# Second attention: first and second scores of two heads on two halves of the rows of TensorE

**Profile.** One profiled execution on the slowest core, in us unless ns is written; L12 is line 12 of the kernel. 1 busy time (PEld: TensorE's weight loads), 2 busy tenths in 40 slices (PEclk: granted clock), 3 DMA queues, 4 the chain that ended last, 5 costly groups with the idle time before them and its releaser, 6 DMA issues.

```text
span 713.7 us, 11635 instructions
## 1 busy us (share of the span) xinstructions
PE 674.2 (94%) x4232; PEld 495.6 (69%) x4232; DVE 542.4 (76%) x948; ACT 454.8 (64%) x909; POOL 206.7 (29%) x233
## 2 busy tenths in 40 slices
PE   7999999999999999999999999998979898999796
PEld 4788888788888888888888888786634443333225
DVE  6588888798987788887889993868577787787303
ACT  2687676787776878766877871647332365666673
POOL 4233121351322233213221126735173411212120
PEclk9999999999999999999999999999998999999999
DMA  5200102100101101100000106206998000000001
GB/s 192 93 1 1 30 17 53 61 2 15 28 4 52 62 1 31 16 16 0 2 16 16 16 17 178 59 1 147 209 204 150 2 1 2 1 3 1 1 1 60
DMA packets 18712, 31.45 MB, mean 44 GB/s; under 512 B 4392, under 2 KB 9512, under 8 KB 18528
## 3 DMA queue, kind: packets, MB, share of 16 engines
q1 hardware_dynamic: 18224, 28.35, 16.4%
q0 software_dynamic: 432, 2.36, 1.6%
HBM read 28.72 MB, written 4.24 MB: 46 GB/s over the span
## 4 chain that ended last, share of the span: by engine, by line
PE 78%; DVE 10%; ACT 4%; issue 3%; POOL 3%; DMA 2%; SPq 1%; POOLq 0%; DVEq 0%; ACTq 0%
PE ps L1494 67%; PE ps L1611 10%; DVE low L1381 3%; POOL xhid L873 2%; ACT pt L1116 1%; DMA qs<-rows 1%; DVE xhid L1439 1%; DVE xn L1163 1%; ACT prob L1008 1%; DVE stats L1145 1%; DVE acc L1305 1%; SPq L731 1%; DMA acc<-x 1%; PE ps L1780 0%; PE ps L1509 0%
## 5 line engine op out<-in xcount | busy, mean ns | idle before, releaser
L1022 ACT ACTIVATE pth<-ps 128x512 fp32r<-128x512 f32 x144 | 84.2, 599 | 53.4 <-PE ps L1611 39.5
L788 POOL CAST oh<-on 128x512 fp32r<-128x512 f32 x32 | 26.2, 818 | 291.9 <-DVE on L1282 184.5
L1381 DVE TENSOR_REDUCE low<-ps 128x1 f32<-128x512 f32 (+3 forms) x192 | 95.8, 550 | 19.1 <-PE ps L1494 18.9
L1266 DVE TENSOR_TENSOR ptl<-ps,pth 128x512 fp32r<-128x512 f32 x144 | 96.7, 684 | 16.0 <-ACT pth L1022 15.6
L1116 ACT ACTIVATE pt<-ps 128x512 f32<-128x512 f32 (+3 forms) x192 | 81.4, 496 | 42.9 <-PE ps L1494 42.1
L1255 DVE TENSOR_REDUCE nmin<-ps 128x1 f32<-128x640 f32 (+6 forms) x88 | 89.8, 1022 | 18.2 <-PE ps L1494 17.5
L1008 ACT ACTIVATE prob<-ps,nmin 128x128 f32<-128x128 f32 (+7 forms) x128 | 94.2, 746 | 12.7 <-DVE nmin L1255 12.5
L1194 DVE COPY_PREDICATED w<-from_on,lut_sb 128x544 f32<-128x544 int16 x120 | 98.5, 857 | 0.1
L981 ACT ACTIVATE from_on<-idxb,below 128x544 bf16<-128x544 bf16 x120 | 85.1, 746 | 0.7 <-DVE w L1194 0.7
L1611 PE MATMUL ps<-ident,prob 128*128 128x128 f32 x576 | 82.0, 273 | 0.0
L1611 PEld LDWEIGHTS ps<-ident,prob 128*128 128x128 f32 x576 | 66.5, 141 | 8.1 <-DVE ptl L1266 0.4
(11 more groups left out here) (220 smaller groups left out, 1529.3 us busy)
## 6 DMA issues: line engine op xcount, KB each, us to landing
rbc<-sums SPq DMA_DIRECT2D x16, 256.0 KB, 3.8
qs<-scratch SPq DMA_DIRECT2D x24, 128.0 KB, 9.7
ks<-scratch SPq DMA_DIRECT2D x24, 128.0 KB, 11.2
wq_st<-wqk SPq DMA_DIRECT2D x4, 640.0 KB, 5.9
idx_st<-idx SPq DMA_DIRECT2D x4, 544.0 KB, 4.5
wo_st<-wo SPq DMA_DIRECT2D x4, 512.0 KB, 3.6
share<-shares SPq DMA_DIRECT2D x4, 512.0 KB, 7.6
acc<-x SPq DMA_DIRECT2D x2, 512.0 KB, 4.5
```

What stands on the lines that cost most here:

```text
L788: pool.tensor_copy(oh[:, u % 2, :], on[:]).then_inc(osplit, 1)
L1022: act.activation(pth[:, b % PT_RING, :], src, ACT.Copy).then_inc(tr_h, 1)
L1266: dve.tensor_tensor(ptl[:, b % PT_RING, :], ps[:, T_BANK + ENTRY_NO[key] % 2, :], f32(pth[:, b % PT_RING, :]), ALU.subtract).then_inc(tr_l, 1)
L1381: dve.tensor_reduce(dst, ps[:, bank:bank + -(-width // BANK), :].rearrange("p b n -> p (b n)")[:, 0:width], AX_X, ALU.min).then_inc(a_min, 1)
```

**Timings so far.**

| what | value |
| --- | --- |
| median of 3 launches | 718.82 us (713.83 to 720.78) |
| the profiled launch | 715.46 us, its span 713.7 us |
| PE (TensorE matmul) busy | 674.2 us, 94% of the span |
| DVE (VectorE) busy | 542.4 us, 76% |
| ACT (ScalarE) busy | 454.8 us, 64% |
| POOL (GpSimd) busy | 206.7 us, 29% |
| chain that ended last | PE 78%, DVE 10%, ACT 4%, issue 3%, POOL 3%, DMA 2%, SPq 1% |

**Task.**

```python
xn = _layernorm(x)
x = x + attn0(xn) + ghost_ffn(xn)            # first layer
xn = _layernorm(x)
# second layer, attention
q, k, v = split_heads(xn @ w_q), split_heads(xn @ w_k), split_heads(xn @ w_v)   # 16 heads of 16
scores = einsum('bhqd,bhkd->bhqk', q, k) / sqrt(16)
scores = where(causal, scores, -inf)
probs  = softmax(scores, axis=-1)
attn   = einsum('bhqk,bhkd->bhqd', probs, v).reshape(b, s, 256) @ w_o
# second layer, mixture of 8 experts (2 taken) with a shared one
return x + attn + shared_out + routed
```

**Patch.**

- q and k are cut into two parts H and L in fp32r instead of three in bf16. Three products (HH, HL, LH) make 48 rows; with the three rows of the extremes that is 51, and the stack of a head is filled with zeros (in `qs`) and ones (in `ks`) to 64 rows.
- Even heads lie on rows 0 to 63 of the array, odd heads on rows 64 to 127. Second scores are issued for two units (an even and an odd head) in a row, first scores for two entries in a row, each into a bank of its own, and the masks of a couple behind both.
- Where two heads' first scores fit a bank (128 or 256 keys), they share one entry, one mask and one reduction: 40 entries for a group instead of 48.
- The middle parts (one ScalarE copy and one VectorE subtraction for each of 8 chunks) are gone. Memsets of the two stacks come in on GpSimd. The extremes of a group go by six DMAs instead of three.

```diff
-TERMS = ("HH", "HM", "MH", "HL", "LH", "MM")
+TERMS = ("HH", "HL", "LH")
+PARTS = "HL"
 SPLIT = 3
-KS = len(TERMS) * HD1
+MINIMA_AT = len(TERMS) * HD1
+SIDES = 2
+SIDE_AT = P // SIDES
...
-        qs = rs.tile("qs", [KS + SPLIT, H1, T], BF16)
-        ks = rs.tile("ks", [KS + SPLIT, H1, T], BF16)
+        qs = rs.tile("qs", [P, H1 // SIDES, T], F32R)
+        ks = rs.tile("ks", [P, H1 // SIDES, T], F32R)
...
-        PASS = [(n, c) for n in range(ITEMS) for c in range(len(key_chunks(n // HG)))]
+        def entry_heads(n, c):
+            return (0, 2) if 2 * entry_width(n, c) <= BANK else (0,)
+        PASS = [(i * HG + h, c) for i in range(TT) for c in range(len(key_chunks(i)))
+                for h in range(HG // len(entry_heads(i * HG, c)))]
...
                 for n in range(SPLIT):
-                    sp.dma_start(qs[KS + n:KS + n + 1, g * HG:(g + 1) * HG, :],
-                                 rows[n * HG:(n + 1) * HG, :]).then_inc(a_dma, 16)
+                    for odd in range(SIDES):
+                        at = odd * SIDE_AT + MINIMA_AT + n
+                        sp.dma_start(f32(qs[at:at + 1, g * (HG // SIDES):(g + 1) * (HG // SIDES), :]),
+                                     f32(rows[n * HG + odd:(n + 1) * HG:SIDES, :])).then_inc(a_dma, 16)
...
-            pool.memset(ks[KS:KS + SPLIT, :, :], 1.0).then_inc(s_ones, 1)
+            pool.memset(f32(qs[:, 0:H1 // SIDES // 2, :]), 0.0).then_inc(s_pad, 1)
+            pool.memset(f32(ks[:]), 1.0).then_inc(s_pad, 1)
...
+            pool.memset(f32(qs[:, H1 // SIDES // 2:, :]), 0.0).then_inc(s_pad, 1)
...
-                dve.scalar_tensor_tensor(out=diff[:, c % 2, :], in0=ps[:, chunk1_bank(at), :], scalar=scale,
-                                         in1=parts["H"][:, mt, half_cols(half)],
-                                         op0=ALU.mult, op1=ALU.subtract).then_inc(p1_diff, 1)
+                dve.scalar_tensor_tensor(out=parts["L"][:, mt, half_cols(half)], in0=ps[:, chunk1_bank(at), :],
+                                         scalar=scale, in1=f32(parts["H"][:, mt, half_cols(half)]),
+                                         op0=ALU.mult, op1=ALU.subtract).then_inc(p1_parts, 1)
...
-                ins = mm(ps[:, bank, 0:m], qs[0:KS, h, i * P:(i + 1) * P], ks[0:KS, h, k0:k0 + m], True, not last)
-                if last:
-                    ins = mm(ps[:, bank, m - P:m], identb[:], maskb[:], False, True)
+                last, heads = is_masked(n, c), entry_heads(n, c)
+                for k, of in enumerate(heads):
+                    r, m_ = stack_rows(h + of), (h + of) // SIDES
+                    ins = mm(ps[:, bank, k * m:(k + 1) * m], qs[r, m_, i * P:(i + 1) * P],
+                             ks[r, m_, k0:k0 + m], k == 0, not last and of == heads[-1])
...
+            def two_first_passes(ta, tb):
+
+                for t in (ta, tb):
+                    bank_open(t)
+                    ins = first_products(*t[1:], turn_bank(t))
+                    if not is_masked(*t[2:]):
+                        ins.then_inc(a_sc, 1)
+                if is_masked(*ta[2:]):
+                    first_mask(*ta[2:], turn_bank(ta)).then_inc(a_sc, 1)
+                    first_mask(*tb[2:], turn_bank(tb)).then_inc(a_sc, 1)
...
-                mm(ps[:, n % AHEAD, 0:q1 - q0], ks[:, g * HG + h, j * P:(j + 1) * P],
-                   qs[:, g * HG + h, q0:q1], True, True).then_inc(b_s, 1)
+                r, m_ = stack_rows(h), (g * HG + h) // SIDES
+                mm(ps[:, n % AHEAD, 0:q1 - q0], ks[r, m_, j * P:(j + 1) * P],
+                   qs[r, m_, q0:q1], True, True).then_inc(b_s, 1)
...
                     pe.wait_ge(b_e, n + 1)
-                    if n + AHEAD < G1 * NU:
-                        scores(n + AHEAD)
-                    for t in turns_beside(g, u):
-                        turn(t)
+                    if n % SIDES == 0 and n + SIDES < G1 * NU:
+                        for next_ in range(n + SIDES, n + 2 * SIDES):
+                            scores(next_)
+                    if u % SIDES == 0:
+                        turns(turns_beside(g, u) + turns_beside(g, u + 1))
```

More of the change, by code:

```diff
@@ L242, in two_layers @@
         parted = Region(keep.at)
-        part_q = {c: parted.tile("part_q" + c, [P, KT, T], BF16) for c in "HML"}
-        part_k = {c: parted.tile("part_k" + c, [P, KT, T], BF16) for c in "HML"}
+        part_q = {"H": parted.tile("part_qH", [P, KT, T], F32R)}
+        part_k = {"H": parted.tile("part_kH", [P, KT, T], F32R)}
         staged = Region(keep.at)
@@ L247, in two_layers @@
         sh_st = staged.tile("sh_st", [P, 3, 2 * D], F32)
-        rest_at = max(looked.at, parted.at, staged.at)
+        r1 = Region(keep.at)
+        vg = r1.tile("vg", [P, 2, TT, HG, 32], F32)
+        att_at = r1.at
+        att = r1.tile("att", [P, TT, D], F32)
+        ot = r1.tile("ot", [P, T], F32)
+        rows = r1.tile("rows", [SPLIT * HG, T], F32R)
+        rden = r1.tile("rden", [P, TT, HG], F32)
+        rest_at = max(looked.at, parted.at, staged.at, r1.at)
         ra = Region(rest_at)
@@ L306, in two_layers @@
         rs = Region(rest_at)
[L308 to L309 removed]
+        qs = rs.tile("qs", [P, H1 // SIDES, T], F32R)
+        small_at = Region(rs.at - 2 * KT * T * SIZE[F32R])
+        part_q["L"] = small_at.tile("part_qL", [P, KT, T], F32R)
+        part_k["L"] = small_at.tile("part_kL", [P, KT, T], F32R)
+        ks = rs.tile("ks", [P, H1 // SIDES, T], F32R)
         assert rs.at <= rm.at
@@ L371, in two_layers @@
         s_xb, s_res = sem("s_xb"), sem("s_res")
-        p1, p1_h, p1_diff, p1_mid, p1_parts = (
-            sem(n) for n in ("p1", "p1_h", "p1_diff", "p1_mid", "p1_parts"))
+        p1, p1_h, p1_parts = (sem(n) for n in ("p1", "p1_h", "p1_parts"))
         s_stack = [sem(f"s_stack{g}") for g in range(G1)]
@@ L400, in two_layers, with stack_rows @@
         shares = nc.dram_tensor("shares", (E, T), BF16, kind="Internal").ap()
-        scratch = nc.dram_tensor("scratch", (2, SPLIT, D, T), BF16, kind="Internal").ap()
-        STACK_DMAS = 2 * len(TERMS)
+        scratch = nc.dram_tensor("scratch", (2, len(PARTS), D, T), F32, kind="Internal").ap()
+        STACK_DMAS = 2 * len(TERMS) * SIDES
+        SCRATCH_DMAS = 2 * len(PARTS)
+        def stack_rows(h):
+            return slice(h % SIDES * SIDE_AT, (h % SIDES + 1) * SIDE_AT)
         CHUNKS = [x_ for half in range(HALVES) for x_ in [("k", half)] + [("q", h, half) for h in range(HG)]] + [
@@ L472, in pass_units @@
             unit = [FIXED_COST + query_cols(*QUADS[u // HG])[1] - query_cols(*QUADS[u // HG])[0] for u in range(NU)] * G1
-            entry = [FIXED_COST + key_chunks(n // HG)[c][1] for n, c in PASS]
+            entry = [FIXED_COST + len(entry_heads(n, c)) * entry_width(n, c) for n, c in PASS]
             at = {}
@@ L476, in pass_units @@
                 u, end = PASS_ENDS[g - 1], PASS_ENDS[g]
-                for k in range(len(PASS)):
+                for k in range(0, len(PASS), SIDES):
                     while sum(entry[:k + 1]) * sum(unit[PASS_ENDS[g - 1]:end]) > sum(entry) * sum(unit[PASS_ENDS[g - 1]:u + 1]):
                         u += 1
-                    at.setdefault(u, []).append(("P", g, *PASS[k]))
+                    at.setdefault(u, []).extend(("P", g, *entry_) for entry_ in PASS[k:k + SIDES])
             return at
@@ L520, in first_pass_places @@
         def first_pass_places():
-            width = [key_chunks(n // HG)[c][1] for n, c in PASS]
+            width = [len(entry_heads(n, c)) * entry_width(n, c) for n, c in PASS]
             place, room, k = {}, 0, 0
@@ L526, in first_pass_places @@
                 place[p] = []
-                while k < len(PASS) and sum(width[:k + 1]) * sum(ROOM.values()) <= room * sum(width):
-                    place[p].append(k)
-                    k += 1
+                while k < len(PASS) and sum(width[:k + SIDES]) * sum(ROOM.values()) <= room * sum(width):
+                    place[p].extend(range(k, k + SIDES))
+                    k += SIDES
             return place
@@ L629, in chunk1_bank @@
             return BANKS1[c]
[L631 to L634, removed]
         LAST_PART = [[QK1.index((s, mt, HALVES - 1)) for mt in range(KT)] for s in "qk"]
@@ L691, in to_scratch @@
                     sp.wait_ge(p1_parts, LAST_PART[side][mt] + 1)
-                    for n, part in enumerate("HML"):
+                    for n, part in enumerate(PARTS):
                         sp.dma_start(scratch[side, n, mt * P:(mt + 1) * P, :],
-                                     parts[part][:, mt, :]).then_inc(s_scratch[mt], 16)
+                                     f32(parts[part][:, mt, :])).then_inc(s_scratch[mt], 16)
             def to_stack(g):
@@ L699, in to_stack @@
                     for i, term_ in enumerate(TERMS):
-                        rows_ = scratch[side, "HML".index(term_[side]), g * HG * HD1:(g + 1) * HG * HD1, :]
```

(86 more changed lines are left out.)

44 lines of the change are left out of this document (10 added, 34 removed).

**Predicted.** TensorE was taken to bound the second attention before the change, VectorE after it. The terms -13.5 - 3 - 1.5 + 7.5 = -10.5 us gave about 709 us from the median of 718.8, range 698 to 722.

**Outcome.** Change in run time: +5.4%.

The changed kernel takes 753.63 us (median of 4 launches, 750.10 to 760.62) against 719.13 us before in the same comparison: a ratio of 1.0537, with a 95% interval of 1.0479 to 1.0595. It is slower by 34.5 us. The profiled launch of the changed kernel has a span of 753.2 us, 39.5 us more than before.

A forecast was written before the change was run, and what follows sets the result against it.

The forecast's parts named there:

- 13.5 us gained in three groups: Second attention, first three groups: about 29.5 us expected for a group, a gain of 4.5 us in each.
- 3 us in the last: Second attention, last group: no first scores, shared by TensorE and ScalarE; expected to gain 3 us.
- If the matmuls of an even and an odd head overlap: Second attention, first and second scores: each kind saves up to 4 us of a group, 6.5 us allowed in all.
- VectorE bounds, 29.5 us for a group: Second attention: TensorE needs about 24 us of a group, VectorE still about 26; VectorE bounds, group about 29.5 us.
- Scores only two ahead: Second attention: with three banks in the ring and this shallower lookahead, a group takes about 29.5 us, not 26.
- Three more issues cost 7.5 us: DMA of the extremes at group starts: 1.7 to 2 us more before each of four groups, 7.5 us.
- Group 0 gains 1.5 us: Group 0's first scores, run beside the experts, were expected to gain 1.5 us.
- The lighter cut of q and k: Cutting q and k into fewer parts was said to lie off the path and gain nothing.
- The way to the other side: fp32r matmuls on two row halves don't overlap, or lose it to weight loads: about 726 us; slower by over 1%: 0.18.

**Why the prediction was wrong.**

I forecast 709 us, faster by 10 us, from four terms: 13.5 us gained in three groups, 3 us in the last, 1.5 us beside the experts, 7.5 us lost to more DMAs. The change made the kernel slower by 34.5 us.

**What failed first: a term that wasn't in the sum, TensorE's clock.** The prediction took the pitch of a matmul at full speed for granted and asked only how many there are and whether they overlap. But the change moves the scores from 96 and 99 rows of the array to 64, and in the changed kernel the granted clock fell to 0.50 (1.2 GHz) in stretches of 7 to 14 us of each group. The lower clock is the main cause of the loss. That the rows bring it down is shown by one run: the kernel before, with nothing altered but that its scores are multiplied over 64 rows, slowed by 5.4% (interval 4.9 to 6.0%), and its mean clock went from about 0.99 to about 0.94. And the changed kernel with its score matmuls kept from overlapping took 825.4 us at a clock near 0.86 on 64 rows, and 755.7 us at a clock near 0.98 on 128.

How much is that in the changed kernel itself? The clock stands at 1.00 or at 0.50, so a mean clock c over a span T means 2 x (1 - c) x T at half speed: 69 us in the profiled launch, 11 us before. Over its four executions, from 748.2 us at 0.964 (54 us at half speed) to 758.6 us at 0.948 (79 us), each microsecond at half speed cost 0.42 us. For the 58 us more than before that is 24 us of the 39.5 between the two spans; if all of it fell on the path, 29 us. In the kernel before on 64 rows the same sum gives 86 to 95 us at half speed in the counted launches, against about 15 in the kernel before beside it: some 76 us more at half speed for 39 us more time, so there the clock is the whole loss.

Not all of the changed kernel's half-speed time is due to the rows. It is 67 us in the mean of its four executions; with the same six DMAs and waits but all 128 rows driven it was 35 us, and in the kernel before with six DMAs 28 us. So about 32 us go with the 64 rows and some 20 us more than before with the longer waits and what is around them. These are estimates: no run kept the overlap and freed the clock. That the 64-row run of the kernel before lost as much as the whole change is a coincidence of size, since its clock was lower (0.94 against 0.955) and it had none of the other losses.

The Trainium skill, page "TensorE: Matmul & The Clock Gate", Part 1, says the gate is set by how busy TensorE has been recently. The falls behind the waits for the DMA agree with that. The profiled launch of the kernel before on 64 rows, a long one of 790.1 us, does not: its clock stood at 0.50 for 170 us while TensorE was busy for 169.72 of them, if busy is read from the profile's PE row. Here the measurement decides.

**"If the matmuls of an even and an odd head overlap": right in kind, too large in size.** I allowed 6.5 us of a group. At full clock two matmuls of 512 columns went from 0.43 to 0.33 us as a couple, two of 256 from 0.25 to 0.19 us, and two of 128 did not gain (0.12 to 0.14 us). With 12 couples of 512 and 4 of each smaller width in each kind of score, that is about 3 us of a group. So this term was sized about twice too large. An fp32r pair takes 0.55 us without overlap, more than the 0.43 us of a bf16 one, so the overlap first has to make that good. The weight load in fp32r, 202 ns on all rows in place of 97, is the likely reason; that was not tried alone. The overlap itself, measured from that, is a factor of 1.67 for two tiles. The Trainium skill, same page, Part 3, lists 3.07 times for four row tiles; that agrees in kind, and no run here has four.

**"VectorE bounds, 29.5 us for a group": wrong.** VectorE's work came out as forecast (29.55, 26.74 and 22.85 us busy), but the groups took 45, 43 and 40 us. VectorE became idler, not the bound: TensorE, at half speed for a part of each group and waiting for longer at its start, fed it late.

**"Scores only two ahead" as a part of that bound: real, but not the loss.** TensorE's waits for ScalarE rose from 1.8 to 10.8 us in three groups. Putting the second scores back to one at a time and three ahead brought them to 0.9 us, and the kernel took 763.0 us, 9 us more; that edit also gives up the overlap of the second scores, and its clock was lower (0.931 to 0.946).

**"Three more issues cost 7.5 us": right in kind, a little small.** Six DMAs in the kernel before cost 9.4 us. The wait at a start rose from 1.4 to 3.2 us in the mean there, which is the term as forecast, and to 3.7 us in the changed kernel; a part of the cost came through the clock behind the longer wait (mean 0.981, against 0.985 to 0.992). Two DMAs instead of six in the changed kernel gave 6.2 us back.

**"Group 0 gains 1.5 us": wrong sign in the profiled launches.** The first second score starts at 575.0 us instead of 568.9. Of these 6.1 us, 4.4 were there before the first issue of a DMA of extremes (569.87 against 565.44), and 2.6 of them already at the issue of the DMA that stores the experts' shares (517.12 against 514.56). Just ahead of that, TensorE ran at a clock of 0.50 from 509.5 to 516.3 us, in the last matmuls of the shared expert and the first of the routed ones, which are the same in both kernels; a window of the changed kernel, then one of the kernel before:

```profile
510.00:520.00 10.00, 9.13 (x46) 5.09 (x45) 3.63 (x8) 2.80 (x4) 6.64 (x5) 0.68 1.04 157
500.00:520.00 20.00, 18.41 (x119) 13.12 (x118) 12.03 (x24) 6.87 (x11) 3.19 (x4) 1.00 0.91 189
```

Why the clock fell there is open. The copies of q and k, which are fp32 now, are not enough to make the start late: the changed kernel with a matmul of constants behind each couple has the same copies, its clock did not fall there in the profiled launch, and its first issue for the extremes came at 564.82 us. So a part of this lateness belongs to the launch that was profiled. The lighter cut of q and k gave nothing, as forecast, so far as the start of the second attention shows it.

**The way to the other side** that I named, no overlap and 726 us, named the wrong mechanism: the overlap came, and the clock went.

What stays open: the parts are not additive, since each wait also moves the clock. Between the two spans of 713.7 and 753.2 us I can put down about 24 us to the clock; the longer waits at the starts are 2.3 us each and the late start 4.4 us, a part of which is the clock's again. How the remainder divides between weight loads in fp32r, the waits for ScalarE and the gain of the overlap is not settled. Other numbers of rows than 64, 96 to 99, and 128 were not run. In the run of the kernel before on 64 rows the values also differ (fewer products, no extremes), as they do in the runs of the changed kernel on 64 and on 128 rows without overlap, and values were not varied by themselves. Why fewer rows bring the clock down is open too.

**What to carry to other kernels.**

Before splitting the array's rows for two small matmuls at a time, look at how the clock does: a stage at PEclk 1.00 with TensorE 90% busy has two things to lose, and here the clock was the larger. A cheap probe is to run the old kernel with its operands sliced to the new number of rows and nothing else changed; here that one run, at 5.4% slower, would have shown beforehand that the clock was at stake. And count the DMAs on a path that starts a stage: each issue cost 0.6 us there, and the wait it lengthened also pulled the clock down.

**What the hardware did that I had not expected.**

- On 64 rows TensorE's granted clock stood at 0.50 for 170 us in the profiled launch (790.1 us), with the engine busy for 169.72 of them; on 96 and 99 rows the same instructions ran at 1.00. Shorter launches of that kernel had 86 to 95 us at half speed, worked out from their mean clocks.
- Filling every wait of 3.8 us with matmuls of constants on 128 rows did not keep the clock: it stood at 0.53 from 585 to 625 us, shortly behind the first of them.
- On 64 rows without overlap the changed kernel took 825.4 us, on 128 rows 755.7 us, though the values differ too: driving more rows for the same columns made it 70 us faster.
- A DMA of three rows of extremes took 2.60 us where one of a single row took 1.82; merging six into two shortened the longest wait from 3.8 to 2.7 us, less than the 2.4 us of four issues.
